# Skipping the table's last row in an expert gather

**Trace summary.** How to read it: one execution, slowest core, us unless ns; L and a number is a source line. 1 busy time by engine, 2 the same in 40 slices (tenths; PEclk the granted TensorE clock), 3 DMA queues, 4 the chain that set the end, 5 groups by cost and what they waited for, 6 DMA issues and landing times.

```text
span 4592.0 us, 43697 instructions
## 1 busy us (share of the span) xinstructions
PE 4026.5 (88%) x13088; PEld 2116.0 (46%) x13088; DVE 2789.5 (61%) x4039; ACT 1438.3 (31%) x1872; POOL 2558.2 (56%) x1692
## 2 busy tenths in 40 slices
PE   7999898999999999986129999898999999999999
PEld 3343433434343434434015555555555555555555
DVE  4858677585858586664646556555656556665521
ACT  3444444444444444533012222222222222222211
POOL 5757586766757575851745727366372753717400
PEclk9999999999999999997559999999999999999999
DMA  4222232322322221225234826457373572626511
GB/s 127 65 62 70 52 79 53 79 60 75 70 70 69 63 69 48 69 51 183 46 71 58 121 70 107 98 80 99 76 116 82 89 120 53 124 77 100 102 39 67
DMA packets 173650, 368.58 MB, mean 80 GB/s; under 512 B 33376, under 2 KB 73760, under 8 KB 171104
## 3 DMA queue, kind: packets, MB, share of 16 engines
q1 hardware_dynamic: 138256, 286.70, 22.0%
q0 software_dynamic: 35072, 79.76, 16.6%
q10 hardware_dynamic: 144, 0.00, 0.0%
HBM read 231.98 MB, written 16.91 MB: 54 GB/s over the span
## 4 chain that ended last, share of the span: by engine, by line
POOL 18%; PE 16%; issue 8%; DVE 7%; DMA 3%; ACT 1%; DVEq 0%; SPq 0%; POOLq 0%; ACTq 0%
POOL s_rows L1234 18%; PE s_ps_o L1633 5%; PE s_ps_a L1648 4%; PE s_ps_b L1648 3%; DMA s_rows<-hidden_table,s_expert_at 2%; PE s_ps_m L1616 1%; PE s_ps_m L1586 1%; DVE s_acc L1452 1%; DVE s_best_at L1367 1%; PE s_ps_a L1676 1%; PE s_ps_m L1610 1%; DVE s_best L1363 1%; DVE s_top_at L1396 0%; DVE s_logits L1523 0%; PE s_ps_m L1600 0%
## 5 line engine op out<-in xcount | busy, mean ns | idle before, releaser
L1234 POOL DMA_INDIRECT s_rows<-hidden_table,s_expert_at x1024 | 1170.8, 1143 | 372.1 <-issue 343.3
L552 DVE TENSOR_SCALAR s_probs<-ps_scores 128x1024 f32<-128x1024 f32 x512 | 616.8, 1208 | 425.0 <-PE ps_scores L677 392.7
L422 ACT ACTIVATE s_probs<-s_probs 128x1024 f32<-128x1024 f32 x512 | 542.0, 1059 | 844.3 <-DVE s_probs L552 840.3
L677 PE MATMUL ps_scores<-s_q_split,s_k_split 128*128 128x512 f32 x2048 | 627.6, 430 | 60.3 <-DVE s_probs L552 32.0
L1633 PE MATMUL s_ps_o<-s_w_out,s_logits 128*128 128x256 f32 x2304 | 576.6, 395 | 106.5 <-DVE s_logits L1551 106.3
L677 PEld LDWEIGHTS ps_scores<-s_q_split,s_k_split 128*128 128x128 f32 x2048 | 355.1, 193 | 531.5 <-issue 334.8
L1633 PEld LDWEIGHTS s_ps_o<-s_w_out,s_logits 128*128 128x128 f32 x2304 | 451.8, 198 | 304.1 <-DVE s_logits L1551 147.3
L691 PE MATMUL ps_av<-s_probs,s_v 128*64 128x512 f32 x2048 | 562.8, 631 | 0.5 <-ACT s_probs L422 0.5
L313 POOL TENSOR_TENSOR s_pool_prob_sum<-s_pool_prob_sum,s_probs 128x1024 f32<-128x1024 f32 x192 | 456.4, 2377 | 66.5 <-ACT s_probs L422 56.5
L1648 PE MATMUL s_ps_a<-s_xg,s_w_in 128*128 128x512 f32 x1024 | 489.8, 601 | 0.0
L1648 PE MATMUL s_ps_b<-s_xg,s_w_sw 128*128 128x512 f32 x1024 | 481.2, 592 | 0.0
(11 more groups left out here) (171 smaller groups left out, 5048.3 us busy)
## 6 DMA issues: line engine op xcount, KB each, us to landing
s_q_split<-s_q_split SPq DMA_DIRECT2D x192, 256.0 KB, 3.6
s_kswap<-s_kraw SPq DMA_DIRECT2D x256, 128.0 KB, 2.3
s_k_split<-s_k_lo SPq DMA_DIRECT2D x128, 256.0 KB, 4.4
s_w_in<-in_w_in SPq DMA_DIRECT2D x64, 512.0 KB, 5.2
s_w_sw<-in_w_sw SPq DMA_DIRECT2D x64, 512.0 KB, 6.6
s_w_out<-in_w_out SPq DMA_DIRECT2D x64, 512.0 KB, 8.0
s_rows<-hidden_table,s_expert_at POOLq DMA_INDIRECT x1024, 4.4
s_gates_all<-gates_by_expert SPq DMA_DIRECT2D x64, 256.0 KB, 7.7
```

The costliest lines, as they stand in the source:

```text
L422: nc.scalar.activation(p, p, ACT.Exp, scale=SCALE).then_inc(exp_done, 1)
L552: nc.vector.tensor_scalar(probs[:, i % PROB_SLOTS, :], ps_s[i % SCORE_SLOTS][:], CLIP / SCALE, -CLIP / SCALE, ALU.min, ALU.max).then_inc(c ...
L677: ins = nc.tensor.matmul(ps_s[i % SCORE_SLOTS][:, a * SEQ:(a + 1) * SEQ], ksplit[:, t % 2, a, kt * P:(kt + 1) * P], qsplit[:, t % 2, a, pa ...
L1234: nc.gpsimd.indirect_dma_start(out=rows[:, u % 2, k, :], out_offset=None, in_=d["table"], in_offset=bass.IndirectOffsetOnAxis(ap=expert_at ...
```

**Old kernel.**

| | before |
|---|---|
| time, median of 3 | 4564.28 us |
| span of the profiled execution | 4592.0 us |
| TensorE (PE) busy | 4026.5 us, 88% |
| VectorE (DVE) busy | 2789.5 us, 61% |
| GpSimd (POOL) busy | 2558.2 us, 56% |
| GpSimd's gathers (line 1234), 1024 of them | 1170.8 us |
| software DMA queue (the gathers, mostly): packets, MB, share of 16 engines | 35072, 79.76, 16.6% |
| the gathers' share of the chain that ended last | 18% |

**Reference program.**

```python
NUM_HEADS, NUM_EXPERTS, NUM_SUB, TOP_K = 4, 4096, 128, 8
...
probs = jax.nn.softmax(fs.astype(jnp.float32), axis=-1).astype(xf.dtype)
i1 = jnp.take_along_axis(ti1, tci // kc, axis=-1)
i2 = jnp.take_along_axis(ti2, tci % kc, axis=-1)
eidx = i1 * NUM_SUB + i2
H_all = _gelu(latents @ W1)                      # 4096 x 128
x_proj = jnp.einsum('nd,fd->nf', xf, W2[:, :D])
hg = H_all[eidx]
act = _gelu(jnp.einsum('nhkf,nf->nhk', hg, x_proj)) * probs
acc = jnp.einsum('nhk,nhkf->nf', act, hg)
out = acc @ Wv / NUM_HEADS
```

**Change tried.** Gathers get a bounds check at 4094, so that an index of 4095 moves nothing. What such an index would have added is computed once per token: the last row's dot product with the token's projection, its gelu, times the sum of the token's probabilities for that row. Those probabilities are set to zero in the ordinary combine. The buffers of rows are cleared once at the start.

```diff
+            sp.dma_start(last_row[:], d["table"][EXPERTS - 1:EXPERTS, :].to_broadcast([P, D_HIDDEN]))\
+                .then_inc(last_row_in, 16)
...
+            nc.gpsimd.memset(rows[:].rearrange("p n k f -> p (n k f)"), 0.0).then_inc(rows_cleared, 1)
+            pool.wait_ge(rows_cleared, 1)
+            pool.sem_inc(passed, 1)
...
                         nc.gpsimd.indirect_dma_start(
                             out=rows[:, u % 2, k, :], out_offset=None, in_=d["table"],
                             in_offset=bass.IndirectOffsetOnAxis(ap=expert_at[:, at:at + 1], axis=0),
+                            bounds_check=EXPERTS - 2, oob_is_err=False,
                         ).then_inc(gathered[u % 2], 16)
...
             def gelu(kb, u):
+                if u == 0:
+                    act.wait_ge(last_steps, (kb + 1) * LAST_STEPS)
+                    nc.scalar.activation(last_act[:], last_dot[:], ACT.Gelu)
...
-            CHOICE_STEPS, ROUTE_STEPS = 11, 4
+            CHOICE_STEPS, ROUTE_STEPS = 14, 4
...
+                    step(12, nc.vector.scalar_tensor_tensor(last_prob[:, gs], expert[:, gs], float(EXPERTS - 1),
+                                                            prob[:, gs], ALU.is_ge, ALU.mult))
+                    step(13, nc.vector.tensor_reduce(last_sum[:, js], last_prob[:, gs].rearrange(
+                        "p (j h) k -> p j (h k)", h=KEY_HEADS), AX.X, ALU.add))
+                    step(14, nc.vector.tensor_tensor(prob[:, gs], prob[:, gs], last_prob[:, gs], ALU.subtract))
+
+            def last_dots(kb):
+
+                nc.vector.tensor_tensor(last_prod[:], proj[:], last_row[:].unsqueeze(1)
+                                        .to_broadcast([P, XT, D_HIDDEN]), ALU.mult).then_inc(last_steps, 1)
+                dve.wait_ge(last_steps, kb * LAST_STEPS + 1)
+                nc.vector.tensor_reduce(last_dot[:], last_prod[:], AX.X, ALU.add).then_inc(last_steps, 1)
...
+                    if u == 0:
+                        nc.vector.tensor_tensor(last_scale[:], last_act[:], last_sum[:], ALU.mult)\
+                            .then_inc(last_scaled, 1)
...
-                    nc.vector.tensor_reduce(acc[:, u % 4, :], r.rearrange("p k f -> p f k"), AX.X,
-                                            ALU.add).then_inc(used, 1)
+                    out = acc[:, u % 4, :]
+                    ins = nc.vector.tensor_reduce(out, r.rearrange("p k f -> p f k"), AX.X, ALU.add)
+                    if u % 2:
+                        ins.then_inc(used, 1)
+                    else:
+                        ins.then_inc(half_summed, 1)
+                        dve.wait_ge(last_scaled, kb + 1)
+                        dve.wait_ge(half_summed, XT * kb + u // 2 + 1)
+                        nc.vector.scalar_tensor_tensor(out, last_row[:], last_scale[:, u // 2:u // 2 + 1], out,
+                                                       ALU.mult, ALU.add).then_inc(used, 1)
...
                     choose(b + 1, 7)
+                    last_dots(b + 1)
```

More of the change, by code:

```diff
@@ L1071, in keys_and_layer1 @@
         rows = sb("rows", [P, 2, HP, D_HIDDEN])
+        last_row, last_prod = sb("last_row", [P, D_HIDDEN]), sb("last_prod", [P, XT, D_HIDDEN])
+        last_prob, last_sum = sb("last_prob", [P, GROUPS, TOP]), sb("last_sum", [P, XT])
+        last_dot, last_act, last_scale = sb("last_dot", [P, XT]), sb("last_act", [P, XT]), sb("last_scale", [P, XT])
         dots, acts = sb("dots", [P, 2, HP]), sb("acts", [P, 2, HP])
@@ L1115, in keys_and_layer1 @@
         used = sem("rows_used")
+        rows_cleared, last_row_in = sem("rows_cleared"), sem("last_row_in")
+        last_steps, half_summed = sem("last_row_steps"), sem("half_summed")
+        last_scaled = sem("last_row_scaled")
         x_loaded = sem("s3_x_loaded")
@@ L1142, in wait_out @@
             eng.wait_ge(misc_out[o.bank(name)], o.out(b, name))
+        LAST_STEPS = 2
         def choices(kb, tile):
@@ L1565, in _ @@
                     choose(0, piece, j)
+            dve.wait_ge(last_row_in, 16)
+            last_dots(0)
             for u in range(HALVES):
```

**Outcome.** The kernel now needs 1.1% more time.

The changed kernel took 4620.84 us (median of 4, 4611.69 to 4625.91) against 4567.9 us on the same chip, 1.0112 times the kernel before, 95% interval 1.0083 to 1.0141. A second measurement, made beside the last experiments, gave 4615.39 against 4566.33 us, 1.0108 (1.0083 to 1.0133). It is about 50 us slower; 55 us faster was forecast.

A forecast was written before the change was run, and what follows sets the result against it. In overlapped batches the gathers were taken as slightly slower than TensorE. Landings 35, plus GpSimd 10 and 20, minus VectorE 7, gave about 55 us less than 4564: 4510 us, range 4395 to 4610.

The forecast's parts named there:

- the gathers bind: Last stage, seven overlapped batches: 128 gathers take 190 us per batch, slightly slower than TensorE's expert steps at 186 us.
- the landings: Arrival of gathered rows in the last stage: skipped fetches save some 5 us per batch, times seven, 35 us.
- GpSimd's term: Gathers on GpSimd: absent descriptors save 5% of 1.48 us each, 10 us in the first batch, perhaps 20 in the others.
- a dearer check: Bounds check adds 0.1 us to each of 1024 gathers, less the landings' 35 us: about 4630 us; slower had 0.22.
- the new VectorE work: New VectorE operations, about 2.5 us per batch, mostly in idle time before the first hidden product; charged 7 us in all.

The follow-up runs named there:

- the last experiments: Two kernels: the change without the check, indices over 4095 spread over the table, 4545.17 us; the same with a check that skips nothing, 4609.74 us.

**Why the forecast of 55 us less became 50 us more.**

**The main cause.** The bounds check makes each of the 1024 gathers hold GpSimd about 50 ns longer, 947 to 997 ns at the median, and GpSimd's gathers set the length of the stage. Two kernels show it that differ in the check alone, with no row skipped in either and the useless fetches spread over the table: the time went from 4545.17 to 4609.74 us, from 0.993 to 1.0094 times the kernel before, 68 us by the distances to their bases, while GpSimd's gathers took 65.0 us more and a batch with gathers beside it 224 to 228 us in place of 216 to 220. With the check alone taken out of the changed kernel it took 4583.40 us, against 4615.39 and 4620.84 us with it. The price is the same whether no index is out of bounds (1000 ns), about 70% (997 ns) or nearly all (1000 ns).

**What was right: the gathers bind.** The forecast held that in the overlapped batches the gather, 190 us, is slightly slower than TensorE's expert steps, 186 us. The gathers do bind, and by more than these 4 us: the changed kernel takes 226.9 us from the first to the last update of a batch's result where gathers run beside it, and 201.7 us in the last batch, which has none. The comparison left out what comes behind a batch's last gather, its landing and the last half's combine: the last update comes 26 to 27 us after that gather ends.

**What was half right: the landings.** Some 35 us were forecast from fewer fetches. A gain of that size was found without the check: with all of the change but the check the kernel took 4583.40 us, and with the useless fetches spread over the table besides 4545.17 us, 38 us less. Its landings on the chain take 2.4 to 2.6 us, but for one of 4.63 us, where the kernel before had 7.15 and 9.87 us. The changed kernel has landings of 2.3 to 2.6 us too, and its gathers' share of the DMA engines fell from 16.6% to 2.8%. The reason given, that three quarters of the traffic go away, was not needed: the kernel that spreads the same traffic and checks it is 0.14% from the changed one.

Under the check, though, the time shows no such gain. The check alone, put on the kernel before with its long landings, cost 29 us, and all of the change but the check 14 us, 43 us together; the kernel with short landings and a check that skips nothing is 43 us above the kernel before. As the intervals add up, this comparison is good to some 18 us. So the landings and GpSimd's time seem not to be two terms that can be added up. Whether shorter landings gave the changed kernel anything is open: a kernel with the whole change, repeated rows and a check that skips nothing was not run.

**What was wrong: the sign of GpSimd's term.** The forecast reasoned that a descriptor that isn't made saves GpSimd time, 5% of 1.48 us per gather, 30 us in all. Nothing is saved: with all, about 30% and nearly none of the rows fetched the queue sends 35072 packets, and a checked gather takes 997 to 1000 ns. The check added 50 ns at the median, and where landings are short the term was a cost of about 65 us in place of a gain of 30. That is the step that failed, and by itself it turns the sum round: 35 - 65 - 7 makes 37 us more. The forecast had named a dearer check as the strongest way to the other side, at 0.1 us a gather and 4630 us; the size was half to two thirds of that, and the outcome about 4618 us. It should have had more than 0.22: the trace of before had no row on what a check costs, and GpSimd's gathers stood on the path.

**What was small: the new VectorE work.** 7 us were forecast. With the check taken out and all the rest of the change kept the kernel took 4583.40 us, 14 us above the kernel before, with an interval of 6 to 28 us. The size was missed by a factor of two, if by that; where these microseconds lie is not settled.

**The ladder.** From the kernel before, in us by the medians, each against the base of its own chip: all but the check +13.6 us; the fetches spread -38.2; a check that skips nothing +68.1; skip in place of spread +5.7, which is within the noise. The steps end at the +49.1 us of the change. By the ratios they are +17, -49, +75 and +6 us, so the two large ones are uncertain by some 10 us. In this order the check takes back the gain of the spread fetches; with the check put on first, the sum above leaves no gain to take back.

The check's price depends on the ground it falls on. Added to the kernel before, where many fetches of one row make landings long, it cost 29 us and GpSimd's total rose by 31.3 us, although the median gather rose by the same 53 ns; some of the longest gathers became shorter. All gathers over 1.8 us run beside VectorE products of two tensors, and a gather under way when a 128x2048 product ends does so itself 0.82 us later, 0.87 us with the check. Where the products fall thus moves GpSimd's total too; why they fell as they did was not tried.

The Trainium skill, "Perfetto Trace Analysis", section "DMA Instruction — SWDGE (GPSIMD)", says that the profiler ends such an instruction when the last descriptor is written, not when the data have moved. The trace agrees: the median gather is 947 ns with repeated rows and 945 ns with spread ones, though the landings on the chain shrink from 2.9 to 9.3 us to 2.4 to 2.6 us, but for one.

**What to carry to other kernels.**

Look first at what an indirect gather costs its issuing engine and whether that engine sets the stage's length; if so, fewer gathers or cheaper ones help, and skipping rows gives neither here, while the option that skips them adds to every gather. If many indices of a gather fall on one row, spreading the useless ones over the table with one small operation gave a gain under 1% without the check's price: 0.993 (0.9906 to 0.9953) against 1.0108 (1.0083 to 1.0133) for the skip. A cost that no row of the trace shows deserves a chance of its own and not a sign by reasoning.

**What the runs showed of the hardware.**

- A bounds check on an indirect gather of 128 indices: 50 to 54 ns more on GpSimd at the median, the same with none, about 70% and nearly all out of bounds.
- A skipped index leaves the packets as they are (35072 in each case) and takes away bytes: 79.76, 33.27 and 13.18 MB.
- A gather waits for VectorE's 128x2048 products of two tensors: one that is under way when the product ends does so itself 0.82 us later (0.87 us with the check), in eight of ten cases within 0.01 us of that, and so holds GpSimd for up to 3.1 us in place of 1.0.
- Fetching one row many times is slow for the DMA engines: 14.8% of 16 engines' span against 6.5% for as many packets and bytes spread over the table. With the row repeated the kernel before had these landings on its chain, in batch 0 and in a later one (start us, us):

```profile
2270.15 3.57 DMA s_rows<-hidden_table,s_expert_at
2293.53 3.63 DMA s_rows<-hidden_table,s_expert_at
...
3682.22 11.13 DMA s_rows<-hidden_table,s_expert_at
```

With the rows spread they are 2.4 to 2.6 us on the chain, in the first batch as later, but for one of 4.63 us; with nearly every index skipped they are 2.1 to 2.2 us. The Trainium skill, "DMA: Bandwidth & Descriptors", section "Anatomy of one DMA — SWDGE (gpsimd) path", fits a DMA's time as 2.0 us and its bytes over 436 GB/s; for a gather's 64 KB that is, as an estimate, 2.15 us, near the spread gathers and below the repeated ones on the chain, 2.9 to 11.2 us.
